# A layer with routed experts on one core: the first chunks written out side by side, the first tiles spread over 40 steps

### What is the reference?

```python
h = _L0_tok_ref(x, conv_w)                      # gather one row per token and tap, add the three
h = h + _L0_attn_ref(_layernorm(h), W_qk, W_v, b_v)     # causal, one head of 128, with a position bias
h = h + _L0_ffn_ref(_layernorm(h), Wr, br, Wgate, bgate, W1, W3, W2)

# inside the last one
tw = _routing_weights(xf, ...)                  # 2 of 4 groups, 2 of 4 experts in each; the rest is 0
for e in range(16):
    out = out + tw[:, e:e+1] * ((silu(xf @ W1[e]) * (xf @ W3[e])) @ W2[e])     # 128 -> 512 -> 128
```

### What was edited?

The opening is no longer part of the stage loop. Each engine has its own written-out list for it, in which chunk 0 goes through its whole front, chunk 1 follows through most of it, and chunk 2 is embedded and scored; all of them use PSUM banks that the tiles do not need yet. The stage loop begins at `k = 0`, and the sends of chunks 0 and 1 stand ahead of it. The 19 tile steps from `t = -3` to `t = 15` are spread over the loop's first 40 steps; from then on every step has a tile, as before.

```diff
-FIRST, LAST = -4, STAGES - 1
-OPENING = {-4: (0, None, None), -3: (1, 0, None), -2: (None, 1, 0), -1: (2, None, 1), 0: (3, 2, None)}
-LAG = 8
+FIRST, LAST = 0, STAGES - 1
+OPEN_STEPS = 40
...
+        def embed_bank(c, b):
+            return ((gate_bank, up_bank0) if c < OPEN_EMBEDDED else (front0, front1))[b]
...
+            return ((gate_bank, up_bank0) if c == 1 else (front0, hid_bank))[b]
...
         def tile_at(k, s):
...
-            t = (k - 1) * STEPS + s - LAG
-            return t if -3 <= t < TILES else None
+            step = k * STEPS + s
+            if step < OPEN_STEPS:
+
+                behind, t = ((step + n) * (STAGE + 3) // OPEN_STEPS - 3 for n in range(2))
+                return t - 1 if t > behind else None
+            t = step - OPEN_STEPS + STAGE
+            return t if t < TILES else None
...
+            store_h1(0)
+
+            sp.wait_ge(scores_done, nth(1, BC - 1))
+            sp.wait_ge(pv_done, nth(1, BC - 1))
+            for p in range(EARLY_PIECES, PIECES):
+                load_weights(p)
+            store_h1(1)
...
+            for c in range(OPEN_ROUTED):
+                for n in range(SLOTS * TC):
+                    send(c, n)
```

The lists of VectorE and ScalarE, each cut (`split` makes the high part of a piece of the weights on ScalarE and the low part on VectorE):

```diff
+            def route_rows(c):
+                softmaxes(c)
+                duels()
+                ranks()
+                choose()
+                keep()
+                weigh(c)
+                locate(c)
...
+            for p, i in parts[0:4]:
+                split(p, i)
+            shifted_logits(0)
+            route_rows(0)
+            for b in range(BC):
+                residual(1, b)
+            embedding_stats(2)
+            dve.wait_ge(h1_ready, nth(1, BC - 1))
+            moments(slice(0, 2))
+            for p, i in parts[4:8]:
+                split(p, i)
+            invert_deviations(slice(0, 2), 4, True)
+            for b in range(BC):
+                normalise(2, b)
+            for p, i in parts[8:12]:
+                split(p, i)
+            shifted_logits(1)
+            route_rows(1)
+            for b in range(BC):
+                values(2, b)
+                scores(2, b)
+            table(1)
+            for p, i in parts[12:]:
+                split(p, i)
```

```diff
+            for b in range(BC):
+                embedding(2, b)
+            for p, i in parts[4:14]:
+                split(p, i)
+            roots(slice(0, 2), 4)
+            normalised_rows(1)
+            copy_x2T(1)
+            for b in range(BC):
+                copy_xT(2, b)
+            choices(1)
+            for b in range(BC):
+                copy_qT(2, b)
+            for p, i in parts[14:]:
+                split(p, i)
```

More of the change, by code:

```diff
@@ L67 @@
 EARLY_FROM = EARLY_PIECES * PART
-RINGED = 4
-EARLY = 5
+EARLY = 4
+OPEN_EMBEDDED, OPEN_ROUTED = 3, 2
 ADDS = 8
@@ L125, in tower_kernel @@
         hid_space = sb("hid_space", [P, 3 * HID])
[L126 to L129, removed]
+        taps_at = [taps_ring] * CHUNKS
+        taps_at[1] = within("taps1", 2 * WEIGHTS + EARLY_FROM, [P, TC, TAPS * D])
+        taps_at[2] = hid_space[:, :].rearrange("p (t n) -> p t n", t=TC)
+        pT_early = within("pT_early", 3 * WEIGHTS + EARLY_FROM, [P, OPEN_ROUTED * BC, 3 * P])
         assert TC * TAPS * D <= WEIGHTS - EARLY_FROM
@@ L149, in tower_kernel, with pT_of @@
         transposed = sb("transposed", [P, TC * P])
-        pT, x2T = transposed[:, 0:3 * P], transposed[:, :]
+        x2T = transposed[:, :]
+        def pT_of(c, b):
+            return pT_early[:, c * BC + b, :] if c < OPEN_ROUTED else transposed[:, 0:3 * P]
         neg_max = sb("neg_max", [P, BC, 2])
@@ L290, in chunks_of, with score_bank, value_bank, attend_bank @@
         def chunks_of(k):
-            return OPENING[k] if k in OPENING else (chunk(k + 3), chunk(k + 2), chunk(k + 1))
+            return chunk(k + 3), chunk(k + 2), chunk(k + 1) if k + 1 >= OPEN_ROUTED else None
+        def embed_bank(c, b):
+            return ((gate_bank, up_bank0) if c < OPEN_EMBEDDED else (front0, front1))[b]
+        def score_bank(c, b):
+            if c >= OPEN_EMBEDDED:
+                return front0
+            return ((gate_bank, up_bank0) if c == 1 else (front0, hid_bank))[b]
+        def value_bank(c, b):
+            return (front1, up_bank1)[b] if c < OPEN_EMBEDDED else front1
+        def attend_bank(c, b):
+            return ((front0, hid_bank) if c < OPEN_ROUTED else (front0, front1))[b]
+        def x2_bank(c):
+            return xs_bank if c < OPEN_ROUTED else front1
+        def route_bank(c):
+            return y_bank if c < OPEN_ROUTED else front1
+        def places_bank(c):
+            return up_bank1 if c < OPEN_ROUTED else front0
         def stage_of(t):
@@ L311, in tile_at @@
         def tile_at(k, s):
-            t = (k - 1) * STEPS + s - LAG
-            return t if -3 <= t < TILES else None
+            step = k * STEPS + s
[4 more added lines that the diff above has]
+            return t if t < TILES else None
         def steps_after():
-            return range((LAST) * STEPS - LAG, TILES)
+            return range((LAST + 1) * STEPS - OPEN_STEPS + STAGE, TILES)
+        OPEN_DEVIATIONS = 4
         def deviations(k):
[L324 to L335, removed]
+            return OPEN_DEVIATIONS + k + 1
         block = ctx.enter_context(nc.Block())
@@ L400, in _ @@
                         store_h1(n)
[L401 to L405, removed]
                     if k == LAST and 9 <= s < 13:
@@ L432, in gather @@
             def gather(c, b):
-                if c >= RINGED:
-                    pool.wait_ge(scores_done, nth(0 if c == RINGED else c - 1, b))
+                if c == EARLY - 1:
+                    pool.wait_ge(scores_done, nth(0, b))
+                elif c >= EARLY:
+                    pool.wait_ge(scores_done, nth(c - 1, b))
                 for t in range(2 * b, 2 * b + 2):
@@ L505, in _ @@
             pool.sem_inc(constants_ready, 1)
-            for c in range(2, EARLY):
+            for c in (2, 3):
                 for b in range(BC):
                     gather(c, b)
+            for c in range(OPEN_ROUTED):
+                for n in range(SLOTS * TC):
+                    send(c, n)
             for k in range(FIRST, LAST + 1):
@@ L536, in embedding @@
                 nc.scalar.copy(h_of[:, c % 2, 2 * b:2 * b + 2, :].rearrange("p t n -> p (t n)"),
-                               (front0, front1)[b][:, 0:SEQ]).then_inc(h_ready, 1)
+                               embed_bank(c, b)[:, 0:SEQ]).then_inc(h_ready, 1)
             def exponentials(c, b):
@@ L551, in copy_pT @@
                 act.wait_ge(probs_transposed, nth(c, b))
[L552 to L556, removed]
+                if c >= OPEN_ROUTED:
+                    if b == 0:
+                        act.wait_ge(logits_done, c)
+                    else:
+                        act.wait_ge(pv_done, nth(c, 0))
+                nc.scalar.copy(pT_of(c, b), attend_bank(c, b)[:, 0:3 * P]).then_inc(pT_ready, 1)
             def roots(which, count):
@@ L573, in copy_xT @@
                 act.wait_ge(xn_transposed, nth(c, b))
-                nc.scalar.copy(xT_of(c, b), front0[:, 0:SEQ]).then_inc(xT_ready, 1)
+                nc.scalar.copy(xT_of(c, b), score_bank(c, b)[:, 0:SEQ]).then_inc(xT_ready, 1)
             def copy_qT(c, b):
                 act.wait_ge(q_done, nth(c, b))
-                nc.scalar.copy(qT_of(c, b), front0[:, 0:SEQ]).then_inc(qT_ready, 1)
+                nc.scalar.copy(qT_of(c, b), score_bank(c, b)[:, 0:SEQ]).then_inc(qT_ready, 1)
             def copy_x2T(c):
                 act.wait_ge(x2_transposed, c + 1)
-                nc.scalar.copy(x2T, front1[:, :]).then_inc(x2T_ready, 1)
+                if 1 <= c < OPEN_ROUTED:
+                    act.wait_ge(logits_done, c)
+                nc.scalar.copy(x2T, x2_bank(c)[:, :]).then_inc(x2T_ready, 1)
             def split(p, i):
@@ L627, in tile_end @@
                     copy_y(t)
-            act.wait_ge(shifts_ready, 1)
+            parts = [(p, i) for p in range(PIECES) for i in range(SUBS)]
+            embed_which, attend_which = slice(0, 1), slice(1, 2)
+            act.wait_ge(constants_ready, 1)
+            for b in range(BC):
+                embedding(0, b)
+            roots(embed_which, 1)
+            for b in range(BC):
+                embedding(1, b)
+            for b in range(BC):
+                copy_xT(0, b)
+            for b in range(BC):
+                copy_qT(0, b)
+            roots(embed_which, 2)
+            for b in range(BC):
+                exponentials(0, b)
+            for b in range(BC):
+                copy_pT(0, b)
+            for b in range(BC):
+                copy_xT(1, b)
+            for b in range(BC):
+                copy_qT(1, b)
+            for p, i in parts[0:2]:
+                split(p, i)
+            roots(attend_which, 3)
+            normalised_rows(0)
+            copy_x2T(0)
+            for p, i in parts[2:4]:
+                split(p, i)
```

(196 more changed lines are left out.)

9 lines of the change are left out of this document (1 added, 8 removed).

### What does the profiler show before the change?

The page is one execution under the profiler, slowest core; times in us unless marked ns, Lnnn a source line. Parts: engine busy times, 40 slices in busy tenths (PEclk is TensorE's granted clock), DMA queues, the critical chain, the costliest instruction groups (busy, mean ns, idle before and its releaser), DMA issues.

```text
span 680.5 us, 14116 instructions
## 1 busy us (share of the span) xinstructions
PE 549.5 (81%) x3373; PEld 472.5 (69%) x3373; DVE 336.1 (49%) x1249; ACT 360.7 (53%) x822; POOL 389.1 (57%) x328
## 2 busy tenths in 40 slices
PE   3754675699889888989898889888779999999940
PEld 2543553588778777878687778777668888888830
DVE  1248778855375547454645653644343333333313
ACT  2344366665466556555656465634335556555520
POOL 6700774057657875786477748747575555555540
PEclk9666777999899999999899999879889999999985
DMA  6992162024233423342333334335433433333338
GB/s 193 399 383 54 53 223 78 26 52 86 59 67 56 98 55 65 64 99 44 63 64 57 56 65 72 61 48 101 85 58 50 54 48 51 51 52 50 43 69 321
DMA packets 65260, 62.45 MB, mean 92 GB/s; under 512 B 9121, under 2 KB 54433, under 8 KB 65185
## 3 DMA queue, kind: packets, MB, share of 16 engines
q0 software_dynamic: 26736, 25.19, 22.4%
q1 hardware_dynamic: 37296, 34.27, 16.9%
q10 hardware_dynamic: 1152, 2.10, 0.8%
HBM read 33.92 MB, written 27.60 MB: 90 GB/s over the span
## 4 chain that ended last, share of the span: by engine, by line
PE 42%; POOL 16%; issue 15%; DVE 11%; DMA 7%; ACT 4%; SPq 4%; DVEq 1%; POOLq 0%; ACTq 0%
PE bank L1170 10%; POOL sums L460 8%; POOL sent L446 7%; PE bank L1142 6%; PE bank L1144 5%; PE bank L1143 5%; PE bank L1163 5%; DMA xs<-sent 2%; DMA sent<-rows,send_to 2%; DMA sums<-y,add_to 2%; POOL taps L437 2%; PE bank L1138 1%; DMA w_raw<-sums 1%; PE bank L1084 1%; DVE hid_space L903 1%
## 5 line engine op out<-in xcount | busy, mean ns | idle before, releaser
L460 POOL DMA_INDIRECT sums<-y,add_to x143 | 224.9, 1573 | 155.1 <-ACT y L613 136.5
L903 DVE SCALAR_TENSOR_TENSOR hid_space<-hid_space,xs,bank 128x512 f32<-128x512 f32 x143 | 106.9, 748 | 209.7 <-PE bank L1144 178.2
L446 POOL DMA_INDIRECT sent<-rows,send_to x128 | 127.7, 998 | 101.1 <-DVE send_to L842 63.0
L1170 PE MATMUL bank<-w_sb,hid_space 128*128 x1144 | 156.2, 281 | 1.7 <-ACT hid_space L599 1.7
L1170 PEld LDWEIGHTS bank<-w_sb,hid_space 128*128 128x128 f32 x1144 | 143.2, 196 | 11.3 <-issue 3.4
L1142 PE MATMUL bank<-w_high,xsT 128*128 x286 | 129.3, 452 | 21.0 <-DVE xsT L892 20.7
L1144 PE MATMUL bank<-w_high,xsT 128*128 x286 | 115.7, 404 | 0.0
L1143 PE MATMUL bank<-w_low,xsT 128*128 x286 | 115.3, 403 | 0.0
L594 ACT ACTIVATE hid_space<-bank 128x512 f32<-128x512 f32 x143 | 85.7, 599 | 33.7 <-PE bank L1144 28.7
L613 ACT COPY y<-bank 128x128 f32<-128x128 f32 x143 | 37.9, 265 | 114.8 <-PE bank L1170 112.5
L599 ACT COPY hid_space<-bank 128x512 f32<-128x512 f32 x143 | 84.0, 587 | 23.8 <-PE bank L1163 23.8
(11 more groups left out here) (189 smaller groups left out, 615.7 us busy)
## 6 DMA issues: line engine op xcount, KB each, us to landing
xs<-sent SPq DMA_DIRECT2D x143, 72.5 KB, 1.9
w_raw<-w SPq DMA_DIRECT2D x16, 512.0 KB, 9.7
w_sb<-w SPq DMA_DIRECT2D x8, 512.0 KB, 11.8
w_raw<-sums SPq DMA_DIRECT2D x16, 256.0 KB, 6.3
sums<-y,add_to POOLq DMA_INDIRECT x143
sums<-y SPq DMA_DIRECT2D x1, 2048.0 KB, 22.7
sums<-h SPq DMA_DIRECT2D x8, 256.0 KB, 2.4
sent<-rows,send_to POOLq DMA_INDIRECT x128, 2.4
```

The costliest lines, as they stand in the source:

```text
L446: nc.gpsimd.indirect_dma_start(out=sent[:, :], out_offset=bass.IndirectOffsetOnAxis(ap=send_to_of[:, c % 2, s, t:t + 1], axis=0), in_=rows ...
L460: nc.gpsimd.indirect_dma_start(out=sums[t % 2][:, :], out_offset=bass.IndirectOffsetOnAxis(ap=add_to[:, t % ADDS:t % ADDS + 1], axis=0), i ...
L903: stt(hid[:, t % 2, :], hid[:, t % 2, :], xs[:, t % RING, bass.ds(column, 1)], up_banks[t % 2][:, :], ALU.mult, ALU.mult).then_inc(hid_rea ...
L1170: last = mm(y_bank[:, 0:D], hidT[:, m * P:(m + 1) * P], w2_sb[:, bass.ds(weights_at[t] + m * D, D)], start=(m == 0), stop=(m == HK - 1))
```

### How fast was the old version?

| | |
|---|---|
| time, median of 3 | 680.73 us (678.76 to 683.82) |
| the profiled execution's own time | 682.28 us |
| its span | 680.5 us |
| mean granted TensorE clock | 0.915 of full |
| TensorE busy | 549.5 us, 81% |
| ScalarE, VectorE, GpSimd busy | 360.7, 336.1, 389.1 us |

### What did the forecast say?

A chain across engines, not one busy engine, was taken as the bound: first load at 107 plus 95 us gives 202 for tile 15 against 205, or 195 with better overlap; taking 5 us off gave 676 us, range 664 to 690.

### What happened to the run time?

New time over old: 1.019, so slower.

The changed kernel takes 693.59 us (median; 691.13 to 695.58) against 679.75 us for the kernel before on the same chip: 1.019 times as long, with a 95% interval of 1.015 to 1.024. The forecast of 676 us, with 664 to 690 as its range, was on the wrong side.

What follows compares the result with a forecast made beforehand.

Steps and rivals of the forecast that it cites:

- when the first load comes: Opening: chunk 0's addresses at about 57 us, chunk 1's at about 83, first tile load at about 107 instead of 113.5.
- what moves step 40 moves the end: From the add of tile 15 on, both kernels do the same work, so the gain is what step 40 moves.
- the sum behind the first load: From first load to add of tile 15: 67 + 8 + 20 = 95 us, so 202 against 205 before.
- 16 tiles at 4.2 us: Tiles behind the first load: 67 us, at the earlier kernel's pace from the add of tile 0 to tile 15.
- three light first steps: First tile steps behind the first load: 2.5 us each, 8 us in the sum.
- that spread steps overlap better: Steps up to tile 15: with somewhat better overlap, as TensorE alone would allow (3.1 us per bare tile), 195 us.
- The other side that the prediction named: Chunk 1's addresses only at 92 us, tileless steps 1.6 us: step 40 at about 220, kernel 695; slower by over 1%: 0.19.

### Why was the prediction wrong?

**The main cause: the first tile step stands ahead of the front work and waits for a load that cannot come yet.** The change spreads the first 19 tile steps over 40 steps, and so puts the first of them at step 2 of the loop. All engines take the steps in order. TensorE reached that step at about 90 us, and the tile, whose rows the sends of chunk 1 complete, was there at 108.15: 18.60 us of waiting, while chunk 2's attention, with its input ready at 90.1, stood behind it. With the written-out opening and the tile steps one per step from step 21, as before, the kernel took 677.8 us. With just the first tile step, a transpose and two copies, moved from there to step 2 it took 694.2 us, as much as the whole change (693.6). With the spread begun at step 12 instead, so that front work runs ahead of the load, it took 678.2 us. Which engine's wait is the dearest was not separated, as ScalarE and VectorE have the tile step in the same place (18.59 and 11.19 us of idle time there).

Two other explanations do not fit. TensorE's clock is not what the two slow kernels share: from 108 to 121 us it was granted 0.76 of full in the changed kernel, 0.74 with the tile steps from step 21, and 0.50 (its lower level, 1.2 GHz) with one early tile step, after 18 us with three matmuls. How much of the loss with one early tile step that lower clock makes stays open. Nor does ScalarE reload its function tables much more often when the steps mix: 11 loads of 1.28 us from 85 to 220 us in the changed kernel, and 9 in each of the other two.

*Right: when the first load comes.* The prediction put chunk 0's addresses at about 57 us and the first load at 107; they came at 56.3 and 106.2. The second hit is in part luck. Chunk 1's addresses came earlier than it thought (77.6 instead of 83), and its sends began at 80.5, as soon as chunk 0's were out; but six of them took 1.50 us and not 0.97, which made up for it.

*Right: what moves step 40 moves the end.* Tile 15 was added 15.3 us later and the span is 12.0 us longer.

*Wrong: the sum behind the first load.* The prediction saw that front work moves from ahead of the load to behind it. It priced this work, spread between tiles, at 1 us a step: 16 tiles at 4.2 us, three light first steps and 20 front steps made 95 us. It counted no wait between the tiles beyond what the 4.2 us hold. Measured from the first tile's transpose to the add of tile 15, it is 111.9 us (108.15 to 220.06), 16.9 more; from the load itself, at 106.2, it is 113.9. The waits are the larger part of that: 8.15 us for the gather of chunk 5 and 5.93 us for the rows of tile 16, where the kernel before had 2.77 and 1.29, so 10.0 us more. If the other 6.9 us all lay in the 20 front steps, each would have cost about 1.35 us instead of 1; that is an estimate, as no run isolates a front step between tiles. Where no tile runs beside it, a front step costs 1.6 us: 20 steps in 32.0 us, in the kernel with one early tile step.

So the time ahead of the load was not won back behind it. At 1.6 us, the 18 us were worth eleven front steps: with the spread begun at step 12, the first transpose came at 110.2 with 13 steps already done, and from there to the add of tile 15 it took 91.8 us. In the kernel before, TensorE was busy for 10.0 of the 18 us from 90 to 108; in the changed one for none.

*Wrong: that spread steps overlap better.* The prediction held 195 us possible for tile 15, if the spread let the engines overlap. Early tiles do help: with tile steps in every fourth step from step 3 and one per step from step 28, the kernel took 686.5 us, 7.7 us less than with only one early tile step (about 3 us of that because its wait for the first load is shorter, 14.73 instead of 17.63 us). But the even spread leaves few tiles beside the sends of chunk 2. There GpSimd issues 16 sends, 4 gathers and the adds in order, and in the changed kernel it issues them one behind the other, 0.3 us apart, from 163.7 to 196 us. TensorE waits for the gather of chunk 5 and then for the rows of tile 16, which may load only after the last of these sends, at 200.9 us. The even spread took 693.6 us, 7.1 us more than the denser one and no less than with one early tile step (694.2 us), so that its early tiles gave nothing in the end.

*The other side that the prediction named* came close in time, 695 us, and even at the add of tile 15 (220 us), but largely by luck. It had steps without a tile at 1.6 us, which was measured only where no tile runs beside them, and addresses of chunk 1 at 92 us, which came at 77.6. It named neither the wait at step 2 nor the waits between the tiles.

*Where the opening's own gain went.* Alone it is worth 2 us: 0.9955 times the kernel before, 0.9936 to 0.9975. The load comes 6 us earlier than before (107.6 in that kernel, 113.5 before), but the first transpose only 1.4 us: 20 weight splits, one block of 12.2 us on VectorE, stand ahead of the stage's own work, and TensorE waits 10.15 us for it. That this wait took the rest was not tested.

### What carries over to other kernels?

Where all engines walk through one schedule in order, the place of a step that waits is as important as its work: put it behind everything that can run without it. When work is spread, work out for each stretch what the engines have left to do until the awaited data come, and begin the sum at that point, not at the data's arrival. An even spread is not a balanced one: tiles belong beside the stretches in which another engine's queue, here the sends on GpSimd, sets the pace anyway.

### What did the runs show of the hardware?

A matmul that waits holds back those behind it, also where their inputs are there: 18.3 us between 90.1 and 108.42 for chunk 2's attention. The Trainium skill, "TensorE: Matmul & The Clock Gate", in the table at its head, allows weight loads to be pulled ahead of matmuls in flight; the trace does not show that ahead of a matmul that waits, as from 90 to 108 us TensorE ran no weight load and no matmul (0.00 us of each).

Sends on GpSimd took longer where they began while one of VectorE's splits ran. From the timeline of the changed kernel, and then of the kernel before:

```profile
85.58 12.19 DVE L969 TENSOR_TENSOR w_low<-w_raw,w_high 128x512 fp32r<-128x512 f32 x20
...
85.61 0.97 POOL L476 DMA_INDIRECT sent<-rows,send_to  x1 [0.30 <-issue]
...
95.90 1.50 POOL L476 DMA_INDIRECT sent<-rows,send_to  x1 [0.30 <-issue]
97.71 0.97 POOL L476 DMA_INDIRECT sent<-rows,send_to  x1 [0.30 <-issue]
```

```profile
104.02 0.68 DVE L887 TENSOR_TENSOR w_low<-w_raw,w_high 128x512 fp32r<-128x512 f32 x1
...
104.14 1.40 POOL L446 DMA_INDIRECT sent<-rows,send_to  x1 [0.30 <-issue]
```

The splits have both inputs in SBUF. In the changed kernel, six sends that begin between 86.9 and 96 us take 1.5 us each, and 0.97 us again when the block ends at 97.8: 3.2 us on the way to the first load. In the kernel before, where the splits run one to three at a time, the delay follows what is left of the split that runs when a send begins: with 0.28 us left (the send at 102.71) it is 0.15 us, with 0.56 us left (104.14) 0.43, and with 0.65 us left (108.38) 0.51. A send that began ahead of the split (101.44, with a split from 101.72) took 0.97 us. The Trainium skill, "SBUF — State Buffer", section "SBUF: two separate sides", says that VectorE and GpSimd share one pair of ports under an exclusive lock for a whole instruction, and that a VectorE operation with two inputs in SBUF takes it against a GpSimd operation that reads SBUF. The trace agrees in so far as the delay ends with the split that runs when the send begins, to within 0.2 us. No run here separates the port from other causes.
